# Routing's fixed point over TensorE: one float32 product an iteration, three iterations or one digit a light row, heavy loads two rows later

## The diff under test

An iteration is now one VectorE operation, whose 32 partial sums TensorE multiplies with a 32x32 (in the last iteration 32x128) matrix of 1/1152 in float32; VectorE reads the new tau from PSUM. Five iterations stand ahead of row 0 (a sixth operation is issued there by VectorE), three in each row after it; the products are put between TensorE's matmul groups and within them. Digits stand one a row from row 15 on, the list in rows 24 to 27. The pieces of hw1 are issued two rows later, and the first four heavy chunks are transposed in rows 30 and 31.

```diff
-        if n >= 14 and (n - 14) % 4 == 0:
-            p = (n - 14) // 4
+        if n >= 16 and (n - 16) % 4 == 0:
+            p = (n - 16) // 4
...
+    e.memset(T["mean32"], 1.0 / 1152.0)
     e.memset(T["tau32"], 4096.0 / 1152.0).then_inc(S["rt_own"], own.up())
...
     for i in range(NITER):
-        e.tensor_scalar(T["j32"], T["es32"], T["tau32"], 0.0, ALU.min, ALU.add,
-                        accum_out=T["a32"]).then_inc(S["rt_own"], own.up())
+        if i > 0:
+            e.wait_ge(S["rt_t"], tp.n)
+        e.tensor_scalar(T["j32"], T["es32"], T["tau32"] if i == 0 else T["pTOT"][0:32, 0:1], 0.0, ALU.min, ALU.add,
+                        accum_out=T["a32"]).then_inc(S["rt_v"], 1)
+        tp.up()
         yield
-        e.wait_ge(S["rt_own"], own.n)
-        e.transpose(T["tr32"], T["a32"].to_broadcast([32, 32])).then_inc(S["rt_own"], own.up())
-        yield
-        e.wait_ge(S["rt_own"], own.n)
-        e.tensor_scalar(T["tj32"], T["tr32"], 1.0 / 1152.0, 0.0, ALU.mult, ALU.add,
-                        accum_out=T["tau32"]).then_inc(S["rt_own"], own.up())
-        yield
-        e.wait_ge(S["rt_own"], own.n)
...
 def routing_pe(e, T, S):
-    n = 1
+    n = 0
+    for i in range(NITER):
+        n += 1
+        rows = 32 if i < NITER - 1 else 128
+        e.wait_ge(S["rt_v"], n)
+        e.matmul(T["pTOT"][0:rows, 0:1], T["mean32"][:, 0:rows], T["a32"], start=True, stop=True).then_inc(S["rt_t"], 1)
+        yield
     e.wait_ge(S["usq"], 32)
-    e.wait_ge(S["rt_v"], n)
-    e.matmul(T["pTOT"][:, 0:1], T["ones1f"], T["tau32"][0:1, 0:1], start=True, stop=True).then_inc(S["rt_t"], 1)
-    yield
...
-PRE_POPS = 36
-SLOT_POPS = 2
...
-HEAVY_AT = 27
-ROUTE_DVE = {k: 1 for k in range(12)} | {k: 2 for k in range(12, 20)} | {21: 1}
-ROUTE_PE = {k: 1 for k in range(1, 11)} | {k: 2 for k in range(13, 21)}
+NPRE_STEPS = 5
+DIG_ROW = 15
+LIST_ROW = DIG_ROW + NDIG + 1
+ROUTE_PE = {(c, k): 1 for c in range(DIG_ROW - 1) for k in range(3)}
+ROUTE_PE |= {(DIG_ROW - 1, 0): 1, (DIG_ROW - 1, 1): 1}
+ROUTE_PE |= {(DIG_ROW + r, 0): 1 for r in range(NDIG)} | {(LIST_ROW - 2, 2): 1}
+ROUTE_PE |= {(LIST_ROW + q, k): 2 for q in range(4) for k in (1, 2)}
+ROUTE_DVE = {(c, k): 1 for c in range(DIG_ROW - 1) for k in range(3)}
+ROUTE_DVE |= {(DIG_ROW - 1, 0): 1, (DIG_ROW - 1, 2): 1}
+ROUTE_DVE |= {(DIG_ROW + r, 0): 1 for r in range(NDIG)} | {(LIST_ROW - 2, 2): 1}
+ROUTE_DVE |= {(LIST_ROW - 1, k): 1 for k in range(3)}
+ROUTE_DVE |= {(LIST_ROW + q, k): 2 for q in range(4) for k in (-1, 0)}
+ROUTE_DVE[LIST_ROW + 3, 0] = 1
+HEAVY_ROWS = {30: (0, 1), 31: (2, 3)}
...
-    pop(PRE_POPS)
+    for _ in range(NPRE_STEPS + 1):
+        next(routing)
     for c in range(NCH):
...
+        route(c, -1)
...
-        pop(2 * SLOT_POPS)
-        route(2 * (c - DIG_SLOT), steps)
+        route(c, 0)
         if c + 10 < NCH:
             second_scale(c + 10)
-            pop(SLOT_POPS)
+        route(c, 1)
+        if c + 10 < NCH:
             second_shift(c + 10)
-            pop(SLOT_POPS)
-        route(2 * (c - DIG_SLOT) + 1, steps)
-        if HEAVY_AT <= c < HEAVY_AT + 4:
-            stage_heavy(c - HEAVY_AT)
+        route(c, 2)
+        for n in HEAVY_ROWS.get(c, ()):
+            stage_heavy(n)
...
+            if j == 2 and row is not None:
+                route(row, 2)
         m.then_inc(S["l_w1"], 1)
...
+            if j == 1:
+                route(c, 1)
...
     light_transpose(6)
+    for _ in range(NPRE_STEPS):
+        next(routing)
     for c in range(NCH):
         g, t = c // 4, c % 4
+        route(c, 0)
...
         light_w2(c)
-        for _ in range(ROUTE_PE.get(2 * (c - DIG_SLOT), 0)):
-            next(routing)
         if g + 1 < NGRP:
-            light_w1(g + 1, t)
-        for _ in range(ROUTE_PE.get(2 * (c - DIG_SLOT) + 1, 0)):
-            next(routing)
-        if HEAVY_AT <= c < HEAVY_AT + 4:
-            heavy_transpose(c - HEAVY_AT)
+            light_w1(g + 1, t, c)
+        for n in HEAVY_ROWS.get(c, ()):
+            heavy_transpose(n)
```

More of the change, by code:

```diff
@@ L231, in _declare @@
     T["es32"] = p1s[0:32, 256:384]
-    T["j32"] = p1s[0:32, 384:512]
-    T["tr32"] = T["K123f"][0:32, 0:32]
-    T["tj32"] = T["K123f"][0:32, 32:64]
+    T["mean32"] = p1s[0:32, 384:512]
+    T["j32"] = T["K123f"][0:32, 0:64].bitcast(BF16)
     T["a32"] = T["K123f"][0:32, 64:65]
@@ L720, in routing_dve @@
     for i in range(NITER):
-        e.tensor_scalar(T["j32"], T["es32"], T["tau32"], 0.0, ALU.min, ALU.add,
-                        accum_out=T["a32"]).then_inc(S["rt_own"], own.up())
-        yield
-        e.wait_ge(S["rt_own"], own.n)
-        e.transpose(T["tr32"], T["a32"].to_broadcast([32, 32])).then_inc(S["rt_own"], own.up())
-        yield
-        e.wait_ge(S["rt_own"], own.n)
-        e.tensor_scalar(T["tj32"], T["tr32"], 1.0 / 1152.0, 0.0, ALU.mult, ALU.add,
-                        accum_out=T["tau32"]).then_inc(S["rt_own"], own.up())
-        yield
-        e.wait_ge(S["rt_own"], own.n)
-    e.memset(T["base"], 0).then_inc(S["rt_v"], 1)
-    tp.up()
-    yield
+        if i > 0:
[3 more added lines that the diff above has]
+        tp.up()
+        yield
+    e.memset(T["base"], 0).then_inc(S["rt_own"], own.up())
     e.wait_ge(S["rt_t"], tp.n)
@@ L848 @@
 SQUARES_AT = [[], [], [], [], [], [12], [13], [14, 15]] + [[c + 8] if c + 8 < NCH else [] for c in range(8, NCH)]
-PRE_POPS = 36
-SLOT_POPS = 2
-DIG_SLOT = -(-(3 * NITER - PRE_POPS) // (4 * SLOT_POPS))
-NSTEP = 3 * NITER
-HEAVY_AT = 27
-ROUTE_DVE = {k: 1 for k in range(12)} | {k: 2 for k in range(12, 20)} | {21: 1}
-ROUTE_PE = {k: 1 for k in range(1, 11)} | {k: 2 for k in range(13, 21)}
+NPRE_STEPS = 5
[12 more added lines that the diff above has]
+HEAVY_ROWS = {30: (0, 1), 31: (2, 3)}
 def dve_program(e, T, S, nc):
@@ L1167, in dve_program, with route @@
     routing = routing_dve(e, T, S, nc)
[L1168 to L1172, removed]
+    def route(c, k):
+        for _ in range(ROUTE_DVE.get((c, k), 0)):
             next(routing)
@@ L1205, in dve_program @@
         pa, pb = T["w2ps"][c % 2]
-        steps = left[0] > 0
+        route(c, -1)
         if c == NACC:
@@ L1420, in light_transpose, with route, light_w1 @@
         m.then_inc(S["l_tp"], 1)
-    def light_w1(g, b):
+    def route(c, k):
+        for _ in range(ROUTE_PE.get((c, k), 0)):
+            next(routing)
+    def light_w1(g, b, row=None):
         k = 4 * g + b
```

## What the kernel has to compute

```python
h = _layernorm(x) * (1 + ca) + sa
x = x + ga * attention(h)                     # 16 heads of 64, x is 4096 x 1024 a core
h = _layernorm(x) * (1 + cb) + sb
light = gelu(rms_norm(h) @ lw1 + lb1) @ lw2 + lb2          # 1024 -> 512 -> 1024, all 4096 rows
s = h @ routing_token
# coor_descent, 50 iterations with k = 1152, eps = 1:
#   a = log k - logsumexp(s + b);  b = -relu(s + a);  scores = exp(s + a + b)
idx = top_k(scores, 1024)
heavy = gelu(rms_norm(h[idx]) @ hw1 + hb1) @ hw2 + hb2     # 1024 -> 4096 -> 1024, 1024 rows
x = x + gb * (light + scatter(heavy, idx))
```

## The kernel as it stood

| | |
|---|---|
| median of the runs | 866.46 us |
| the profiled execution's own time | 862.04 us |
| its span (slowest core) | 860.4 us |
| spans of the eight cores | 849.3 to 860.4 us |
| busy TensorE, VectorE, ScalarE, GpSimd | 746.6, 488.9, 438.8, 115.4 us |
| TensorE busy from 540 to 560 us, 560 to 580 us | 13.34, 16.28 us of 20 |
| mean granted TensorE clock | 0.974 of full speed |

### Profiler output for the unedited kernel

How to read it: one execution, slowest core, us unless ns; L and a number is a source line. 1 busy time by engine, 2 the same in 40 slices (tenths; PEclk the granted TensorE clock), 3 DMA queues, 4 the chain that set the end, 5 groups by cost and what they waited for, 6 DMA issues and landing times.

```text
span 860.4 us, 15483 instructions; the slowest of 8 cores (849.3 to 860.4 us)
## 1 busy us (share of the span) xinstructions
PE 746.6 (87%) x4660; PEld 371.7 (43%) x4660; DVE 488.9 (57%) x1323; ACT 438.8 (51%) x850; POOL 115.4 (13%) x164
## 2 busy tenths in 40 slices
PE   0746888999999999999777988689999999999994
PEld 0733444444555555454333333234444444444442
DVE  3337967887777788999878777774500212100120
ACT  1133356877887887777667878676034200243000
POOL 7021000001000000000103342333220001000001
PEclk9999999999999999999979899999999999999998
DMA  8999998359999997200625799998999212200113
GB/s 165 173 161 171 235 238 191 103 142 198 173 173 136 129 128 131 83 28 30 159 59 101 147 229 225 226 213 184 214 205 164 78 25 38 37 0 2 25 24 50
DMA packets 43299, 111.71 MB, mean 130 GB/s; under 512 B 5841, under 2 KB 6097, under 8 KB 43218
## 3 DMA queue, kind: packets, MB, share of 16 engines
q0 software_dynamic: 26896, 65.80, 48.5%
q1 hardware_dynamic: 16322, 44.92, 18.5%
HBM read 104.66 MB, written 52.43 MB: 183 GB/s over the span
## 4 chain that ended last, share of the span: by engine, by line
PE 55%; DVE 17%; issue 11%; DMA 9%; ACT 4%; POOL 1%; DVEq 1%; POOLq 0%; ACTq 0%; another core or an unknown queue 0%; SPq 0%
PE pX L1496 6%; PE pCR L1496 6%; DMA WVb<-WV 5%; PE pVA L1308 4%; PE pVB L1310 4%; PE pX L1352 4%; PE pCR L1352 4%; PE pVA L1512 3%; PE pCB L1513 3%; PE pVB L1513 3%; PE pCA L1512 3%; DVE cvt L1063 2%; DMA y<-x 2%; DVE cvt L1064 1%; PE pCR L1431 1%
## 5 line engine op out<-in xcount | busy, mean ns | idle before, releaser
L1308 PE MATMUL pVA<-WVb,hT 128*128 128x512 bf16 x256 | 98.8, 386 | 1.6 <-DVE big L1072 1.6
L1310 PE MATMUL pVB<-WVb,hT 128*128 128x512 bf16 x256 | 98.5, 385 | 0.0
L1352 PE MATMUL pX<-OWb,ob 128*128 128x512 bf16 x256 | 63.3, 391 | 1.3 <-ACT ob L568 1.0
L1352 PE MATMUL pCR<-OWb,ob 128*128 128x512 bf16 x256 | 60.5, 379 | 0.0
L1496 PE MATMUL pCR<-OWb,x 128*128 128x512 bf16 x256 | 60.5, 379 | 0.0
L1496 PE MATMUL pX<-OWb,x 128*128 128x512 bf16 x256 | 60.5, 379 | 0.0
L1237 DVE TENSOR_TENSOR h<-pVA,Rb 128x512 f32<-128x512 f32 x4 | 2.8, 691 | 100.0 <-PE pVB L1513 100.0
L709 ACT ACTIVATE WVb<-pX,hcol 128x512 bf16<-128x512 f32 x16 | 11.0, 687 | 87.6 <-PE pX L1496 87.6
L568 ACT ACTIVATE ob<-pX,bvF 128x128 bf16<-128x128 f32 x128 | 36.5, 368 | 29.2 <-PE pX L1336 29.2
L405 POOL TENSOR_SCALAR n2g<-n2c 128x1 f32<-128x1 f32 x32 | 10.8, 337 | 295.5 <-ACT big L583 203.1
L524 ACT ACTIVATE hbf<-x,nb,rs 128x1024 bf16<-128x1024 f32 x32 | 39.7, 1239 | 3.9 <-DVE nb L925 3.7
(11 more groups left out here) (352 smaller groups left out, 1833.6 us busy)
## 6 DMA issues: line engine op xcount, KB each, us to landing
x<-x_in SPq DMA_DIRECT2D x32, 512.0 KB, 12.5
y<-x SPq DMA_DIRECT2D x32, 512.0 KB, 13.3
x<-wmod POOLq DMA_DIRECT2D x24, 512.0 KB, 49.5
y<-x POOLq DMA_DIRECT2D x24, 512.0 KB, 9.2
d_hw<-hw POOLq DMA_DIRECT2D x4, 2048.0 KB, 90.1
x<-d_hw POOLq DMA_DIRECT2D x4, 2048.0 KB, 14.2
x<-hw POOLq DMA_DIRECT2D x4, 2048.0 KB, 37.0
d_h<-ob SPq DMA_DIRECT2D x20, 256.0 KB, 5.8
```

The costliest lines, as they stand in the source:

```text
L1308: e.matmul(T["pVA"], T["hT"][:, j * 128:(j + 1) * 128], T["WVb"][:, j * 1024: j * 1024 + 512], start=(j == 0), stop=(j == 7))
L1310: m = e.matmul(T["pVB"], T["hT"][:, j * 128:(j + 1) * 128], T["WVb"][:, j * 1024 + 512: (j + 1) * 1024], start=(j == 0), stop=(j == 7))
L1352: m = e.matmul(T[bank], T["outT"][:, j * 128:(j + 1) * 128], T["OWb"][:, j * 1024 + half * 512: j * 1024 + half * 512 + 512], start=(j == ...
```

## On the chip

New time over old: 1.010, so slower.

The kernel after takes 871.23 us (median of 4 runs, 870.82 to 873.35), the kernel before 865.15 us beside it: a ratio of 1.010, with a 95% interval of 1.0072 to 1.0128. It is 1% slower, where 1% faster was forecast. Executions in which one die ran at a lower clock are left out of every ratio here, though not of the plain medians of before, and where a trace caught one, only the cores of the other die are read.

A forecast was written before the change was run, and what follows sets the result against it. No engine is full in the light stage; VectorE bounds the digit rows, and later rows and the heavy stage follow TensorE. Even up to row 15, -11 us digits, +3 us gathers: -8 us of 866, forecast 857.5 us, range 847 to 869.

The forecast's parts named there:

- Five products' round trips ahead of row 0, about 1 us each, start it 4 us later: Before row 0: five steps with round trips of about 1 us start it 4 us later, but VectorE's rows 4 us sooner.
- Three products a row make TensorE's row about 5.3 us, and up to row 15 the change comes out even: Light rows to 15: TensorE's row about 5.3 us where VectorE set 4.95; later hw1 loads' gain eaten by the products.
- The strongest way to the other side: lockstep of products and VectorE makes a row 6 us: Iteration rows take 6 us and gathers land 10 us late: about +10 us, 876 us; no chance of its own given.
- Later hw1 loads remove GpSimd's waits, 3 to 5 us of TensorE: Up to row 15: GpSimd waits of 6.4 and 5.5 us go, which cost TensorE 3 to 5 us and some slow clock.
- Digits one a row save 11 us: Rows 15 to 22: one digit each needs 2.7 + 2.6 us of VectorE, 43 us for 8 rows, before 54: -11 us.
- The first heavy transposes wait for the gathers, 3 us: Rows 28 to 30: list ends in row 27, not 25, gathers start late and the first heavy transposes wait: +3 us.

## Review

### Why the prediction was wrong

Forecast was 857.5 us, 1% faster; the kernel takes 871.23 us, 1.010 times the kernel before (1.0072 to 1.0128), above the range of 847 to 869 us.

The main cause is a ring through VectorE, TensorE and ScalarE that the change closes. Each iteration's product on TensorE waits for a sum on VectorE that stands behind the normalising of a later chunk, and one of these products stands ahead of the row's transposes. ScalarE copies the transposes before it scales a chunk, and VectorE may normalise the next chunk into one of its two buffers only when that scaling is done. Round the ring it is 6.36 us, and the light rows of the iterations came 6.37 us apart. When ScalarE scaled ahead of its copy, with everything else as in the changed kernel, a row took 5.30 us, rows 0 to 14 took 85.0 us and not 98.0, and the kernel 0.9933 of the kernel before and not 1.010. The same order in the kernel before gained nothing (1.0029).

- *Five products' round trips ahead of row 0, about 1 us each, start it 4 us later.* A round trip took 0.81 us (products at 447.23 and 448.04 us). Row 0 began 3.0 us later in the median, but from one trace to the next this start moves by as much. Where old and new routing ran beside each other, it came 1.3 to 1.9 us later with the new one: on one chip 446.4 and 446.1 us, with ScalarE's order turned and with the first product moved, for 444.8 with the old routing and unused products in it; on another 449.8 us, with the loads put back, for 447.9 with the old routing and ScalarE's order turned. The cores of one trace begin it up to 6 us apart, so the term was too large, but its size stays rough.
- *Three products a row make TensorE's row about 5.3 us, and up to row 15 the change comes out even.* The first half is right: 5.30 us with products alone and with the ring broken. The second half is the step that failed. The sum set TensorE's new work in a row, 5.3 us, against the 4.95 us that VectorE had set before, and left out what the two wait for through ScalarE: the row took 6.37 us, and rows 0 to 14 took 12.4 us more.
- *The strongest way to the other side: lockstep of products and VectorE makes a row 6 us.* This came about, at 6.37 us and with ScalarE as the third member, and it was priced at 876 us, together with gathers that land 10 us late, which they did not. It stood only as the other side of the forecast, and the range ended at 869, under it.
- *Later hw1 loads remove GpSimd's waits, 3 to 5 us of TensorE.* Alone they were worth more: 0.9917 (0.9891 to 0.9943), some 7 us of 860. In the changed kernel the ring seems to hide this: with the loads put back, rows 0 to 14 took 98.2 us against 98.0, though no ratio of the whole kernel backs it.
- *Digits one a row save 11 us.* Right: 52.7 us became 39.8, 12.9 less, and TensorE no longer waits for a digit in a steady row.
- *The first heavy transposes wait for the gathers, 3 us.* The size was near, 14.6 for 10.8 us from row 28 to the first heavy product, the reason was not: the gathers landed in time but for 0.54 us. Two pairs of transposes, at the end of rows 30 and 31, leave VectorE four scalings of 1.2 us in a row, and the first heavy product waits 2.41 us for the last. Behind it the granted clock was 0.86 for 20 us, where before it was 1.00, and the stretch to the second layer took 61.7 us for 58.9; this was not in the sum.

With the ring broken the kernel was 0.7% faster than before, near the 1% that the sum had without the ring. But the later loads alone gave 0.8%. Beside them, the kernel with the ring broken is 13.1 us shorter in the digit rows (39.7 for 52.8), and longer by 5.0 in rows 0 to 14 (85.0 for 80.0), by 3.8 on the way into the heavy products (14.6 for 10.8) and by 1.7 in the first of these (60.6 for 58.9): most of what the new routing saves it gives back. The two ratios, 0.9933 (0.991 to 0.9955) and 0.9917, overlap in their intervals, so no gain of the new routing over the later loads alone is shown.

Under "Optimization Strategy" the Trainium skill's page "Perfetto Trace Analysis" says that the same gap, repeated over a stretch on the engine that should be full, can mean that there is no room for the next tile, for lack of buffers or by the tiles' size. The trace agrees in part: VectorE's gap of 2.55 us comes back row after row and waits for one of two buffers, though VectorE is not the fullest engine. But the gap went to 1.43 us and the row to 5.30 without a further buffer, by the order on the engine that frees it.

### What to carry to other kernels

When a step moves from one engine to a product that another engine waits for in order, write down what each instruction waits for around a whole row, through every engine and every buffer, and add the times from start to start round each closed path. The longest path sets the row, even if no engine is busy all the time. Where it is too long, look first for an operation that stands behind a wait which it doesn't need, as the scaling behind the copy did here.

### What the runs showed of the hardware

A small float32 product between bf16 matmuls (32x32 weights, one column) cost TensorE 0.25 us: three of them made a row of 4.54 us into one of 5.30, though the record shows 0.22 us for the pair of passes. Three in each of rows 0 to 13 of the kernel before cost that kernel nothing measurable (0.9993, interval 0.9966 to 1.002).

GpSimd's power of a 128x1 column, which makes a chunk's inverse norm (L406, the L407 of before), took 0.57 us in the median before and 1.66 us after, on the slowest core 41.7 us in all for 23.0; GpSimd's busy time rose from 115.4 to 132.7 us by it. Little hangs on it: on that core of after ScalarE waited 1.6 us in all for these powers. In the timelines of VectorE and GpSimd of after, core 2, it starts just behind VectorE's L1099, an operation on a whole chunk, and ends 0.44 us behind its end:

```profile
544.26 1.28 DVE L1099 SCALAR_TENSOR_TENSOR h<-h,rs,SBb 128x1024 f32<-128x1024 f32 x1 [0.17 <-DVE h L1093]
```

```profile
544.32 1.66 POOL L406 TENSOR_TENSOR knc<-n2g,kcol 128x1 f32<-128x1 f32 x1
```

It is so on all eight cores of after: the 176 powers that start while an L1099 runs take 1.37 to 1.67 us and end 0.42 to 0.44 us behind it, and the other 80 take 0.57 to 0.58 us. With ScalarE's order turned, so that only 10 of the 256 powers start during an L1099, these 10 take 1.66 to 1.67 us and the others at most 0.61.

The Trainium skill's page "SBUF — State Buffer", under "SBUF: two separate sides", states that VectorE operations with two inputs in SBUF and GpSimd operations that read SBUF lock one port pair against each other: whichever starts first has it for the whole instruction. The trace agrees in one direction, the power behind L1099, by the numbers above. In the other direction it shows no wait: in before 44 of VectorE's two operations on a chunk started during a short power, and they took 1.28 us in the median, as the others did.
